# Bias terms split around the key products, stream updates in pairs, and the last output product in split form

## The diff under test

The terms for the query bias are computed first; those for the key bias, and the dot product of the biases, come after the key sums. The key sums are computed in the order third, first, second block of keys, without waits on scaling steps, and the third one goes into the terms' bank. The unit products that keep TensorE active go from 2 + 5 to 2. VectorE updates streams in pairs, so that an update waits for the one before the last, and takes both banks' statistics itself before the low parts of the queries. The last output product of the first attention takes split form: three more weight tiles are taken apart in the loop (steps 41, 43 and 45), ScalarE writes the high part, VectorE the low part, and 18 products take the place of 6.

```diff
-WO_STEPS = {2: 0, 4: 1, 6: 2, 15: 3, 22: 4, 24: 5, 28: 6, 35: 7, 37: 8}
+WO_STEPS = {2: 0, 4: 1, 6: 2, 15: 3, 22: 4, 24: 5, 28: 6, 35: 7, 37: 8, 41: 9, 43: 10, 45: 11}
+WO_KEPT = PACKS * (KV - 1)
...
-COMBINE_AT, KEYS_AT, KEYS_STEPS = HALF_STEPS - 68, HALF_STEPS - 32, 2
-WARM_STEPS = range(HALF_STEPS - 5, HALF_STEPS)
-WARM_START, WARM_MIX = 6, 2
+COMBINE_AT = HALF_STEPS - 68
+WARM_STEPS = range(HALF_STEPS - 2, HALF_STEPS)
+WARM_START = 6
...
-                    if i == KV - 1:
-                        nc.scalar.activation(o_last[:, :, :], of, ACT.Copy).then_inc(o_packed_ready, 1)
-                    else:
-                        if i > 1:
-                            act.wait_ge(y_done, i - 1)
-                        nc.scalar.activation(o_hi[:, i % 2, :, :], of, ACT.Copy).then_inc(o_hi_ready, 1)
+                    if i > 1:
+                        act.wait_ge(y_done, i - 1)
+                    nc.scalar.activation(o_hi[:, i % 2, :, :], of, ACT.Copy).then_inc(o_hi_ready, 1)
...
+            take(("pack", KV - 1, 0))
             dve.wait_ge(y_done, KV - 1)
...
+            pe.wait_ge(o_hi_ready, KV)
+            pe.wait_ge(wo_lo_ready, KV * PACKS)
+            kept = (KV - 1) % 2
+            def last_product(h, high, low, start, stop):
+                for j in range(PACKS):
+                    mm = pe.matmul(ps[0:T, Y_LAST_BANKS[h], 0:HALF], high[:, kept, j, :], low[j][:, h * HALF:(h + 1) * HALF],
+                                   start=start and j == 0, stop=stop and j == PACKS - 1)
+                return mm
+            for h in range(2):
+                last_product(h, o_hi, wo_hi, True, False)
+                last_product(h, o_hi, wo_lo, False, False)
             pe.wait_ge(o_packed_ready, KV)
-            for h, bank in enumerate(Y_LAST_BANKS):
-                for j in range(PACKS):
-                    mm = pe.matmul(ps[0:T, bank, 0:HALF], o_last[:, j, :], wo[:, (KV - 1) * PACKS + j, h * HALF:(h + 1) * HALF],
-                                   start=j == 0, stop=j == PACKS - 1)
-                mm.then_inc(s.y_last_done, 1)
+            for h in range(2):
+                last_product(h, o_lo, wo_hi, False, True).then_inc(s.y_last_done, 1)
...
-        MIX_BANKS, KEY_BANKS, PE_STREAM = (3, 4, 5, 6), (3, 4, 5), STREAMS - 1
+        MIX_BANKS, KEY_PLACES, PE_STREAM = (3, 4, 5, 6), ((3, 0), (4, 0), (2, 24)), STREAMS - 1
+        KEY_ORDER = (2, 0, 1)
...
+            act.wait_ge(terms_done, 2)
+            nc.scalar.activation(bias_terms[:, 1, :], ps[:, TERM_BANK, NK:2 * NK], ACT.Copy).then_inc(terms_ready, 1)
+            nc.scalar.activation(bias_dot[:, :], ps[0:T, TERM_BANK, DOT_AT:DOT_AT + 1], ACT.Copy).then_inc(terms_ready, 1)
             act.wait_ge(sunk, 1)
...
-            for i in range(STREAMS):
+            for first in range(0, STREAMS, 2):
                 for j in range(STREAMS):
-                    if j:
-                        dve.wait_ge(mixed, count)
-                    elif i == PE_STREAM:
-                        dve.wait_ge(block_mixed, 1)
-                        s.count(nc.vector.bn_stats(s.stats[:, 0, :], s.x[:, 0:HALF]))
...
+                    for i in (first, first + 1):
+                        if j:
+                            dve.wait_ge(mixed, count - 1)
+                        if j == STREAMS - 1 and i == PE_STREAM:
+                            dve.wait_ge(block_mixed, 1)
...
+                dve.wait_ge(mixed, count)
+                h = first // 2
+                s.count(nc.vector.bn_stats(s.stats[:, h, :], s.x[:, h * HALF:(h + 1) * HALF]))
...
-            for v, (w, b) in enumerate(((wk1, bq1), (wq1, bk1))):
+            def terms(v):
+                w, b = ((wk1, bq1), (wq1, bk1))[v]
                 for m in range(NK):
                     for k in range(NK):
                         mm = pe.matmul(ps[:, TERM_BANK, v * NK + m:v * NK + m + 1], w[:, k, m * 128:(m + 1) * 128], b[:, k:k + 1], start=k == 0, stop=k == NK - 1)
...
+            terms(0).then_inc(terms_done, 1)
             pe.wait_ge(s.chain, s.links_at[COMBINE_AT])
...
-            for c, (f0, n) in enumerate(SB):
-                pe.wait_ge(combined_ready, KEY_BANKS[c] - COMBINE_BANKS[0] + 1)
+            for place, c in enumerate(KEY_ORDER):
+                f0, n = SB[c]
+                if place:
+                    pe.wait_ge(combined_ready, place)
                 for k in range(NK):
-                    pe.wait_ge(s.chain, s.links_at[KEYS_AT + KEYS_STEPS * (c * NK + k)])
...
                 mm.then_inc(keys_done, 1)
+            pe.wait_ge(keys_ready, 1)
+            terms(1)
...
+            mm.then_inc(terms_done, 1)
             pe.wait_ge(base_steps, 4)
             pe.wait_ge(combined_ready, NK)
-            pe.wait_ge(terms_ready, 2)
-            s.keep_clock(pe, IDLE_BANK, WARM_MIX)
-            pe.wait_ge(keys_ready, NSB)
+            pe.wait_ge(terms_ready, 3)
```

More of the change, by code:

```diff
@@ L321, in first_attention @@
         p = sb("p", [128, P_RING, GT])
-        o_natural, o_last = sb("o_natural", [T, G, HD]), sb("o_last", [128, PACKS, T])
+        o_natural = sb("o_natural", [T, G, HD])
         o_hi, o_lo = (early[:, (2 * P_RING + i) * GT:][:, 0:2 * PACKS * T].rearrange("p (s j t) -> p s j t", j=PACKS, t=T) for i in (0, 2))
@@ L595, in high_wo @@
                     act.wait_ge(qrow_done, KV)
-                nc.scalar.activation(wo_hi[i], wo[:, i, :], ACT.Copy).then_inc(wo_hi_ready, 1)
+                if i == WO_KEPT:
+                    act.wait_ge(y_done, 1)
+                nc.scalar.activation(wo_hi[i % WO_KEPT], wo[:, i, :], ACT.Copy).then_inc(wo_hi_ready, 1)
             high_second(0)
@@ L746, in vector @@
                     dve.wait_ge(wo_hi_ready, i + 1)
-                    nc.vector.tensor_tensor(wo_lo[i], wo[:, i, :], wo_hi[i].bitcast(F32), ALU.subtract).then_inc(wo_lo_ready, 1)
+                    nc.vector.tensor_tensor(wo_lo[i % WO_KEPT], wo[:, i, :], wo_hi[i % WO_KEPT].bitcast(F32), ALU.subtract).then_inc(wo_lo_ready, 1)
             low_probabilities(STEPS - 1)
@@ L984, in later_stages @@
         xT = sb("xT", [128, NK, T])
-        wq1, wk1 = (raw[:, at + i * NK * D:at + (i + 1) * NK * D].rearrange("p (k n) -> p k n", n=D) for i in range(2))
+        wk1, wq1 = (raw[:, at + i * NK * D:at + (i + 1) * NK * D].rearrange("p (k n) -> p k n", n=D) for i in range(2))
         combined = raw[:, at + 2 * NK * D:at + 3 * NK * D].rearrange("p (k n) -> p k n", n=D)
@@ L1079, in later_stages, with key_place @@
         TG = NF // NSB
+        def key_place(c):
+            bank, first = KEY_PLACES[c]
+            return ps[0:T, bank, first:first + SB[c][1]]
         def block_tiles(c):
@@ L1249, in scalar @@
                     act.wait_ge(terms_done, 1)
-                    nc.scalar.activation(bias_terms[:, :, :], ps[:, TERM_BANK, 0:2 * NK].rearrange("p (v k) -> p v k", k=NK),
-                                         ACT.Copy).then_inc(terms_ready, 1)
-                    nc.scalar.activation(bias_dot[:, :], ps[0:T, TERM_BANK, DOT_AT:DOT_AT + 1], ACT.Copy).then_inc(terms_ready, 1)
+                    nc.scalar.activation(bias_terms[:, 0, :], ps[:, TERM_BANK, 0:NK], ACT.Copy).then_inc(terms_ready, 1)
                     act.wait_ge(terms_ready, 1)
@@ L1265, in scalar @@
                 if i in PART_PIECES:
-                    c = PART_PIECES.index(i)
+                    place = PART_PIECES.index(i)
+                    c = KEY_ORDER[place]
                     f0, n = SB[c]
-                    act.wait_ge(keys_done, c + 1)
-                    nc.scalar.activation(key_part[:, f0:f0 + n], ps[0:T, KEY_BANKS[c], 0:n], ACT.Copy).then_inc(keys_ready, 1)
+                    act.wait_ge(keys_done, place + 1)
+                    nc.scalar.activation(key_part[:, f0:f0 + n], key_place(c), ACT.Copy).then_inc(keys_ready, 1)
+            act.wait_ge(terms_done, 2)
+            nc.scalar.activation(bias_terms[:, 1, :], ps[:, TERM_BANK, NK:2 * NK], ACT.Copy).then_inc(terms_ready, 1)
+            nc.scalar.activation(bias_dot[:, :], ps[0:T, TERM_BANK, DOT_AT:DOT_AT + 1], ACT.Copy).then_inc(terms_ready, 1)
             act.wait_ge(sunk, 1)
@@ L1361, in vector @@
             count = 0
-            for i in range(STREAMS):
+            for first in range(0, STREAMS, 2):
                 for j in range(STREAMS):
-                    if j:
-                        dve.wait_ge(mixed, count)
-                    elif i == PE_STREAM:
-                        dve.wait_ge(block_mixed, 1)
-                        s.count(nc.vector.bn_stats(s.stats[:, 0, :], s.x[:, 0:HALF]))
[L1369 to L1372, removed]
+                    for i in (first, first + 1):
[3 more added lines that the diff above has]
+                            dve.wait_ge(block_mixed, 1)
+                        to = x_streams if j == STREAMS - 1 else base_sum
+                        nc.vector.scalar_tensor_tensor(out=to[:, i, :], in0=xn_streams[:, j, :], scalar=sink[:, i, j:j + 1],
```

(34 more changed lines are left out.)

## What the kernel has to compute

```python
x = x + tanh(g_xattn[0]) * attention0(layernorm(x), ctx)      # 16 heads, 4 key/value heads, 100 queries, 1544 keys
#   attention0 ends with: out @ Wo.T                            # 100 x 1536 times 1536 x 512
x = x + tanh(g_ffn[0]) * streams(layernorm(x))
#   streams: logits x_norm @ W_res.T; H_res = sinkhorn_log(logits), 50 iterations over a 4 x 4 matrix per row
#            x_mixed[i] = sum_j H_res[i, j] * x_stream[j]       # 4 streams of 128 columns
x = x + tanh(g_xattn[1]) * attention1(layernorm(x), ctx)
#   attention1: Q = text @ Wq.T + bq; K = ctx @ Wk.T + bk; softmax(Q K.T * scale) @ ctx   # 1444 keys, 512 wide
x = x + tanh(g_ffn[1]) * swiglu(layernorm(x))                 # 1376 hidden
```

## Baseline

| | |
|---|---|
| time, median of 3 runs | 274.99 us (274.72 to 275.06) |
| the profiled execution | 274.92 us, span of its slowest core 273.0 us |
| spans of the 8 cores | 269.5 to 273.0 us |
| busy PE / DVE / ACT / POOL | 255.1 / 168.5 / 159.4 / 125.1 us |
| share of PE in the chain that ended last | 73% |

### Profiler output for the unedited kernel

The page is one execution under the profiler, slowest core; times in us unless marked ns, Lnnn a source line. Parts: engine busy times, 40 slices in busy tenths (PEclk is TensorE's granted clock), DMA queues, the critical chain, the costliest instruction groups (busy, mean ns, idle before and its releaser), DMA issues.

```text
span 273.0 us, 3898 instructions; the slowest of 8 cores (269.5 to 273.0 us)
## 1 busy us (share of the span) xinstructions
PE 255.1 (93%) x1339; PEld 214.1 (78%) x1339; DVE 168.5 (62%) x485; ACT 159.4 (58%) x332; POOL 125.1 (46%) x82
## 2 busy tenths in 40 slices
PE   7799999999999999999999838699999999999995
PEld 6699999997889888888897523499545797766795
DVE  2677435624869685784443578888888855674221
ACT  3778745263277785885988546751649834575120
POOL 8255483457037343634443023959175840156500
PEclk9999999999999999999999975555599999999999
DMA  6995321009400000000000049996268425700001
GB/s 142 298 312 183 115 78 52 0 0 312 151 0 2 0 0 2 2 0 2 0 1 1 2 124 306 278 293 214 96 207 224 175 90 182 231 0 4 0 0 32
DMA packets 9836, 28.09 MB, mean 103 GB/s; under 512 B 1448, under 2 KB 4080, under 8 KB 9432
## 3 DMA queue, kind: packets, MB, share of 16 engines
q1 hardware_dynamic: 9816, 27.83, 32.9%
HBM read 27.62 MB, written 0.20 MB: 102 GB/s over the span
## 4 chain that ended last, share of the span: by engine, by line
PE 73%; DMA 12%; ACT 7%; DVE 3%; SPq 2%; issue 1%; ACTq 0%
PE ps L144 11%; PE ps L146 11%; PE ps L145 11%; DMA t_bk<-in_bk 5%; PE ps L1504 5%; PE ps L1583 4%; PE ps L851 4%; PE ps L906 3%; PE ps L903 3%; PE ps L904 3%; DMA a_raw<-in_ctxT 3%; DMA t_rows<-in_wgT 2%; DMA t_raw<-in_wgT 2%; PE ps L1639 1%; DVE a_maxima L701 1%; PE ps L1638 1%
## 5 line engine op out<-in xcount | busy, mean ns | idle before, releaser
L510 POOL TENSOR_TENSOR a_early<-a_p,a_early 128x400 fp32r<-128x400 f32 x29 | 33.4, 1153 | 48.1 <-ACT a_early L623 47.9
L701 DVE TENSOR_REDUCE a_maxima<-ps 100x1 f32<-100x384 f32 (+1 forms) x64 | 34.5, 556 | 10.4 <-PE ps L851 9.4
L1191 POOL TENSOR_TENSOR t_halves<-t_raw,t_halves 128x1024 fp32r<-128x1024 f32 (+2 forms) x9 | 22.8, 2549 | 29.1 <-ACT t_halves L1217 23.9
L632 ACT ACTIVATE a_p<-ps 128x400 f32<-128x400 f32 (+1 forms) x52 | 26.0, 501 | 14.7 <-PE ps L146 14.1
L623 ACT ACTIVATE a_early<-a_p 128x400 fp32r<-128x400 f32 (+1 forms) x52 | 27.6, 530 | 0.0
L851 PE MATMUL ps<-a_k_hi,a_q_hi 96*100 96x384 f32 (+1 forms) x64 | 22.4, 352 | 1.0 <-DVE a_maxima L701 0.8
L685 DVE TENSOR_TENSOR a_k_lo<-ps,a_k_hi 96x384 fp32r<-96x384 f32 (+3 forms) x24 | 13.4, 559 | 13.8 <-ACT a_k_hi L554 13.6
L489 POOL TENSOR_TENSOR a_wq_lo<-a_raw,a_wq_hi 128x1536 fp32r<-128x1536 f32 x4 | 14.0, 3508 | 15.5 <-ACT a_wq_hi L589 15.5
L722 DVE TENSOR_TENSOR a_early<-a_p,a_early 128x400 fp32r<-128x400 f32 (+1 forms) x23 | 13.2, 574 | 12.5 <-ACT a_early L623 12.2
L144 PE MATMUL ps<-a_wkv_hi,a_early 128*128 128x384 f32 (+2 forms) x58 | 20.3, 350 | 0.0
L146 PE MATMUL ps<-a_wkv_hi,a_early 128*128 128x384 f32 (+2 forms) x58 | 19.9, 343 | 0.0
(11 more groups left out here) (316 smaller groups left out, 691.8 us busy)
## 6 DMA issues: line engine op xcount, KB each, us to landing
a_raw<-in_wqT SPq DMA_DIRECT2D x4, 768.0 KB, 6.2
a_raw<-in_woT SPq DMA_DIRECT2D x1, 3072.0 KB, 12.5
t_rows<-in_ctx SPq DMA_DIRECT2D x5, 512.0 KB, 6.2
t_raw<-in_ctxT SPq DMA_DIRECT2D x3, 722.0 KB, 7.2
t_raw<-in_wgT SPq DMA_DIRECT2D x3, 688.0 KB, 5.5
a_raw<-in_ctxT SPq DMA_DIRECT2D x8, 192.0 KB, 7.1
t_raw<-in_wdT SPq DMA_DIRECT2D x1, 1536.0 KB, 9.7
t_rows<-in_wuT SPq DMA_DIRECT2D x2, 688.0 KB, 6.0
```

Of the source, the lines that this page charges most:

```text
L510: nc.gpsimd.tensor_tensor(low, of, high.bitcast(F32), ALU.subtract).then_inc(p_lo_ready, 1)
L632: nc.scalar.activation(p[0:n, g % P_RING, :], ps[0:n, SCORE_BANKS[g % S_BANKS], 0:GT], ACT.Exp, scale=scale).then_inc(exp_done, 1)
L701: nc.vector.tensor_reduce(maxima[:, i * G + g, c:c + 1], ps[0:T, turn_bank(use), 0:CHUNKS[c][1]], AX.X, ALU.max).then_inc(rough_max, 1)
L1191: nc.gpsimd.tensor_tensor(low, of, high.bitcast(F32), ALU.subtract).then_inc(piece_lo, 1)
```

## Measured

About level: a run takes 0.35% more time than it did.

| | before | changed |
|---|---|---|
| time, median (6 runs each, on one chip) | 274.76 us | 275.66 us (275.48 to 275.84) |
| ratio, 95% interval | | 1.0035 (1.0024 to 1.0046) |
| spans of the 8 cores | 269.5 to 273.0 us | 271.8 to 273.7 us |
| mean granted TensorE clock of the cores | 0.930 to 0.937 | 0.924 to 0.944 |

The kernel is 0.9 us slower, not faster: a third of a per cent, but clear of the noise. In some executions the cores of one die or both are granted a clock of 0.81 instead of 1.00 from some 190 to 200 us on (whole times near 284 to 288 us); ratios leave these out, and where there was hardly any other (the split product alone, unit products between the moved ones, the old unit products put back), distances within the trace are read in place of the whole time.

What follows compares the result with a forecast made beforehand. Bound by VectorE's scaling chain up to the first stream update at 215.00, then TensorE from the mixing on. 274.99 - 3.3 + 2 + 0.2 = 273.9; 271.9 if the clock holds; forecast 273.7 us, range 271.4 to 275.6.

Steps and rivals of the forecast that it cites:

- the early release of ScalarE would bring the fourth stream's end forward: Second attention, before the queries: ScalarE released at about 187 instead of 193.30, fourth stream ending near 217, some 3.3 us earlier.
- the clock would fall, but give back only some 2 us: TensorE from the moved products at 209 to 214: queries partly at half speed, +2 us; clock holds with chance 0.25.
- The forecast's strongest way to slower: Second attention: clock stays at 0.50 through all queries and the first scores, costing 4.5 us, giving 276.4 us.
- the last output product gives nothing: First attention's end: eighteen shorter products take about 2.3 us instead of 2.81, but VectorE's statistics hold the second half: nothing.
- three more weight splits cost about 0.2 us: First attention's loop: three more weight splits on ScalarE, in a nearly full loop, cost about 0.2 us.
- streams in pairs would not hold the path back: VectorE's stream updates in the mixing: two streams in step take about 1.44 us, as one stream did, without delay.

## Looking back

### Why the prediction was wrong

- **The main cause of the slowdown** is the granted TensorE clock. The change puts one-column products in a row just ahead of the stream mixing: 3.6 us of them for the key bias's terms, 0.8 to 1.5 us for the biases' dot product, then a wait of 0.4 us. While they ran or within 1.0 us of the last of them the clock fell from 1.00 to 0.50 (between 209 and 216 us depending on the core), and it came back only between 221 and 225 us. The queries behind the mixing took 5.8 to 7.3 us instead of 4.1 on every core. With the same order, but these products spread among the dense key sums and the idle time behind them filled with unit products, the clock stayed at 1.00, the way from the first stream update to the first score fell from 8.3 to 9.8 us to 6.4 us on seven of eight cores, and the kernel took 0.9911 of the time before (0.9881 to 0.9942). The two halves of that edit were not run apart. With the kernel's old unit products put back alone, and all cores at 0.81, the clock fell on all eight before the first of them ran. A second, smaller loss is the split last product of the first attention: 0.48 us on every core.
- **That the early release of ScalarE would bring the fourth stream's end forward** was right. ScalarE takes the terms at 186.9 instead of 193.3 us, and the fourth stream ends 2.46 us behind the first stream update on every core. The gain is 2.9 us on the slowest core, where 3.3 was expected; but before, the cores were spread from 2.55 to 5.40 us here, so the mean gain is only 1.9 us. The fallen clock is in this too: the fourth stream's products took 2.03 us, and in the kernel whose clock held they took 1.27 and ended 1.70 us behind the first update.
- **That the clock would fall, but give back only some 2 us: this is the step that failed.** The fall was foreseen with a chance of 0.75. Its cost was sized from one recovery in the kernel before, 4.3 us after the start of dense products of 512 columns on its slowest core, as if the queries would run at half speed for part of their length. That was one of eight: on the cores of that trace the clock rose 3.3 to 5.7 us after those products began (2.9 to 6.1 in the changed kernel). In the changed kernel it rose 6.0 to 9.3 us after the fourth stream's products of 100 columns began. In the slowest core TensorE was busy nearly without a break from 215.84, and the clock rose at about 225.0 (its mean over 224 to 226 was 0.75), so nearly all of the four query blocks ran at 0.50. They cost 3.2 us more than before on that core (7.34 against 4.12) and 1.7 to 2.7 on the others, 2.4 in the mean. That is more than the mean gain of 1.9 us. The forecast's strongest way to slower, half speed through all queries and the first scores for 4.5 us, came true but for the scores: the clock was back before the first of them on every core.
- **That the spread between cores can be left out of the sum** was a hidden step. Before, the slowest core was the one whose fourth stream ended latest behind the first update (5.40 us); after, it is the one whose clock came back last. A gain read on a slow core is not the kernel's gain if another core takes its place.
- **That the last output product gives nothing** was right: its 18 products took 2.34 us instead of 2.81, and the stretch from the last weighing to the first update, which holds them, grew by 0.05 us. **That three more weight splits cost about 0.2 us** was mis-sized: with the split last product alone the loop took 22.06 to 22.09 us instead of 21.62 to 21.64, 0.44 us more. The traces tell which of the three it was. Behind the first added copy on ScalarE (0.62 us, at 137.47 on core 0) the exponentials ran 0.43 to 0.46 us later than before on every core, where ScalarE had no idle time; behind the second they ran no later than that, and the 0.27 us of the third were made up within one step, where ScalarE had idled 0.17 to 0.45 us for TensorE ahead of exponentials. So the price is that of the first copy's place.
- **That streams in pairs would not hold the path back** held in the changed kernel, where TensorE was slow. A pair took 2.2 us (215.41 to 217.57), where two streams one after the other took 2.9; I had counted on about 1.44. At full clock TensorE does wait for the pairs, 0.34 and 0.36 us ahead of two transposes, and on six of eight cores the queries took 4.70 instead of 4.12 us.
- The sum with the measured terms, from the slowest core before to the slowest after: -2.94 (fourth stream) + 3.22 (queries) + 0.48 (first attention) = +0.76 us, where the slowest span grew by 0.7 and the medians of the times by 0.90. For the mean of the cores it is -1.92 + 2.37 + 0.48 = +0.93 us, and the mean span grew by 0.93. The forecast had -3.3 + 2 + 0.2: 1.2 of the 1.9 us between the sums lie in the queries' term.

The Trainium skill, TensorE: Matmul & The Clock Gate, Part 1, says that "the default state is throttled, and activity releases the throttle". The traces agree in that the clock rose from 0.50 to 1.00 behind the start of the dense products on every core. But a busy engine alone was not followed by a rise here: with products of one column it read 4.00 of 4.00 us busy in each of three windows from 180 to 192 us on the slowest core before the change, and the granted clock was 0.50 in all three.

### What to carry to other kernels

Work moved off a critical release is not free because the engine has time for it: ask what it does to the engine's clock just ahead of the next critical stretch, and put thin products between dense ones instead of in a row. Price a fallen clock by the whole critical stretch behind it at half speed, and read the recovery on every core of the trace, as one core shows one draw of it. And compare every core's distance between two fixed events, before and after: here the loop's 0.44 us, hidden in the whole times, was plain within 0.03 us on all eight. A copy added to a loop costs by its place: look for the steps in which the engine still idles.

### What the runs showed that was not expected

- With one-column products in a row TensorE reads as 100% busy, and the clock fell to 0.50 all the same during them or within 1.0 us of their end, on every core of the changed kernel, at different moments (within 208 to 210 us on core 0, within 214 to 216 on core 1), with the same program.
- With one unit product of 128 columns behind each one-column product the clock stood at 1.00 through the 7 us that they took, on all four cores at full clock. Behind them, over the dot product and a wait of 0.41 us, it fell on three of these four, and stood on the fourth.
- Query blocks of 100 columns took 2.03 us at 0.50 and 1.06 at 1.00. The clock rose 6.0 to 9.3 us after the products of 100 columns began; behind products of 512 columns it rose after 3.3 to 5.7 us in the kernel before and 2.9 to 6.1 in the changed one.
- Of three copies of 0.6 us added to ScalarE in the loop, one lengthened it by 0.44 us and two by nothing.
